# Feed-forward fed from half the rows, router in column groups, fewer operations per search round, and the last norms' factors in PSUM

**Trace summary.** One profiled execution on the slowest core, in us unless ns is written; L12 is line 12 of the kernel. 1 busy time (PEld: TensorE's weight loads), 2 busy tenths in 40 slices (PEclk: granted clock), 3 DMA queues, 4 the chain that ended last, 5 costly groups with the idle time before them and its releaser, 6 DMA issues.

```text
span 645.7 us, 11927 instructions
## 1 busy us (share of the span) xinstructions
PE 539.6 (84%) x4513; PEld 451.1 (70%) x4513; DVE 447.3 (69%) x1476; ACT 269.2 (42%) x749; POOL 166.3 (26%) x143
## 2 busy tenths in 40 slices
PE   2698995999998399699998998999838879998875
PEld 2465554999988288577787887888725668667765
DVE  2356563656658968936989889889699786057676
ACT  3354140031320042248657757856816604433330
POOL 6011014000000500505335344343416103401164
PEclk9989697999997779689999999999967979999898
DMA  8975101400000000000020030000000000000027
GB/s 179 183 157 140 39 2 39 79 1 1 1 1 2 0 1 3 0 1 2 2 59 2 1 60 1 2 18 2 2 1 1 1 1 2 1 0 2 0 51 151
DMA packets 35620, 19.14 MB, mean 30 GB/s; under 512 B 33736, under 2 KB 34056, under 8 KB 35560
## 3 DMA queue, kind: packets, MB, share of 16 engines
q1 hardware_dynamic: 34376, 17.87, 13.1%
q0 software_dynamic: 288, 0.27, 0.3%
q10 hardware_dynamic: 896, 0.20, 0.2%
HBM read 11.45 MB, written 3.21 MB: 23 GB/s over the span
## 4 chain that ended last, share of the span: by engine, by line
PE 58%; DVE 22%; ACT 12%; issue 4%; DMA 2%; SPq 1%; DVEq 0%; ACTq 0%
PE PS L655 8%; ACT XTB L991 7%; PE PS L629 7%; PE PS L647 6%; PE PS L731 6%; PE PS L869 6%; DVE POS L1326 4%; ACT UC L947 4%; PE PS L859 4%; PE PS L550 3%; PE PS L562 3%; PE PS L704 3%; PE PS L742 3%; DVE BIG L1318 2%; PE PS L539 2%
## 5 line engine op out<-in xcount | busy, mean ns | idle before, releaser
L1155 POOL TENSOR_TENSOR BIG<-BIG,XTB 112x512 f32<-112x512 f32 x56 | 71.7, 1280 | 126.0 <-ACT XTB L991 126.0
L1326 DVE BATCH_NORM_STATS2 POS<-BIG 112x6 f32<-112x64 f32 x672 | 92.9, 211 | 15.4 <-POOL BIG L1155 14.5
L991 ACT ACTIVATE XTB<-PS,ZT 112x64 f32<-112x64 f32 x448 | 96.0, 392 | 3.0 <-PE PS L655 2.6
L704 PE MATMUL PS<-IDENT,BIG 112*128 112x112 f32 x392 | 58.7, 292 | 40.4 <-DVE BIG L1370 24.5
L704 PEld LDWEIGHTS PS<-IDENT,BIG 112*128 112x128 f32 x392 | 44.9, 157 | 51.9 <-DVE BIG L1370 36.4
L947 ACT COPY UC<-PS 128x448 f32<-128x448 f32 x84 | 54.5, 726 | 57.1 <-PE PS L704 57.0
L655 PE MATMUL PS<-SWD,UC 128*112 128x128 f32 x448 | 68.2, 285 | 1.1 <-ACT XTB L991 1.1
L936 ACT ACTIVATE UC<-XS,BIAS 128x784 f32<-128x784 f32 x24 | 22.6, 947 | 94.2 <-DVE XS L1291 94.2
L655 PEld LDWEIGHTS PS<-SWD,UC 128*112 128x112 f32 x448 | 53.4, 176 | 8.1 <-ACT XTB L991 1.7
L869 PE MATMUL PS<-R,XS 128*112 128x128 f32 x448 | 55.0, 284 | 3.4 <-DVE BIG L1483 3.4
L869 PEld LDWEIGHTS PS<-R,XS 128*112 128x112 f32 x448 | 53.4, 186 | 5.7 <-issue 4.9
(11 more groups left out here) (185 smaller groups left out, 850.3 us busy)
## 6 DMA issues: line engine op xcount, KB each, us to landing
XS<-in_x SPq DMA_DIRECT2D x16, 588.0 KB
XS<-R SPq DMA_DIRECT2D x8, 448.0 KB, 8.1
out<-BIG SPq DMA_DIRECT2D x14, 196.0 KB, 3.2
POS<-in_pos SPq DMA_DIRECT2D x1, 392.0 KB, 15.7
R<-in_L_ffn_w SPq DMA_DIRECT2D x4, 64.0 KB, 2.2
out<-BIG SPq DMA_DIRECT2D x2, 112.0 KB, 2.7
out<-BIG SPq DMA_DIRECT2D x2, 84.0 KB, 2.1
CM<-in_L_attn_Dm ACTq DMA_DIRECT2D x4, 32.0 KB, 10.0
```

Of the source, the lines that this page charges most:

```text
L704: last = nc.tensor.transpose(PS[:, b + n % 2, TT * g:TT * g + TT], T[:, k, 8 * h + 2 * g:8 * h + 2 * g + 2, :], IDENT[0:TT, 0:TT])
L991: ins = nc.scalar.activation(GEL[:, n % 2, CH * b:CH * b + CH], PS[0:TT, DIRECT_BANK[u], CH * b:CH * b + CH], ACT.Gelu, bias=ZT[:, s % 2, ...
L1155: g_.tensor_tensor(tv, tv, GEL[:, u % 2, :].rearrange("p (b c) -> p b c", b=8), ALU.add).then_inc(gel_used, 1)
L1326: ins = v_.bn_stats(ST[:, h, 8 * k + b, :], src[:, k, 8 * h + b, :])
```

**Starting point.**

| | before |
|---|---|
| median of 3 runs (lowest to highest) | 649.83 us (640.79 to 650.52) |
| the profiled execution: its own time / its span | 647.63 / 645.7 us |
| TensorE, products: busy | 539.6 us (84%) |
| VectorE busy | 447.3 us (69%) |
| ScalarE busy | 269.2 us (42%) |
| GpSimd busy | 166.3 us (26%) |

**Reference program.**

```python
h = tok(x, ...)
h = h + attn(_layernorm(h), ...)
x = _layernorm(h)
weights = (jnp.einsum('bsd,do->bso', x, wr) + br)[..., 0]
k = max(1, int(0.5 * s))                       # s = 784
kk = k - 1 if k > 1 else 1
_, idx = jax.lax.top_k(weights, k)
sel_idx = idx[:, :kk]
sel = jnp.take_along_axis(x, sel_idx[:, :, None], axis=1)
y = gelu(sel @ w1 + b1) @ w2 + b2              # 64 -> 256 -> 64
y = y * w_sel[..., None]
h = h + jnp.zeros_like(x).at[batch_idx, sel_idx].set(y) + x
```

**Modification.** The first product (`up`) takes its 64 channels of one image from one half of the rows with a plain copy of `w1`, instead of a block-diagonal matrix over 128 rows; each hidden tile then holds 128 hidden channels of one image. The second product (`down`) multiplies by 64 columns instead of 128. Three PSUM banks serve the first product instead of four; the fourth holds the sums and factors of the last norms. The order on TensorE is other: pairs 0 and 1 are ahead of the transposes of the last projection, and pair 2 and the second products of pair 3 lie between the projections. The router writes four groups of 32 columns; each image then has eight neighbouring partitions. The search keeps its prefix in PSUM as a float's bits, with thresholds precomputed, and its small product now comes ahead of the piece of feed-forward. ScalarE evicts all second products; GpSimd and VectorE share the final weighting and adding, two pairs at a time.

```diff
         def up(g, q):
+                r, s = q // 2, q % 2
+                for a, rows in enumerate(halves):
+                    n = 8 * g + 2 * q + a
+                    if n >= 3:
+                        pe.wait_ge(f_ev, n - 2)
...
-                    mm(PS[:, n % 4, 0:HN], W1[:, q, :], UC[:, g, HN * s:HN * s + HN],
+                    mm(PS[:, n % 3, 0:HN], W1[rows, 128 * r:128 * r + 128], UC[rows, g, HN * s:HN * s + HN],
                        start=True, stop=True).then_inc(f_mm, 1)
...
-                    for q in range(4):
-                        last = mm(PS[0:TT, YB0 + s, 128 * (k - 4 * s):128 * (k - 4 * s) + 128],
-                                  HID[:, g % 2, q, TT * k:TT * k + TT], W2[:, q, :], start=(q == 0), stop=(q == 3))
+                    for a in range(2):
+                        c0 = 128 * (k - 4 * s) + 64 * a
+                        for r in range(2):
+                            last = mm(PS[0:TT, YB0 + s, c0:c0 + 64], HID[:, g % 2, 2 * a + r, TT * k:TT * k + TT], W2[:, r, :],
+                                      start=(r == 0), stop=(r == 1))
...
-            for g in range(FIRST):
+            for g in range(2):
                 for part in range(4):
                     pair(g, part)
-                if g == 0:
-                    transposes(5, 1)
-                    for k in range(NT):
-                        project(1, k)
+            transposes(5, 1)
+            for k in range(NT):
+                project(1, k)
+                if 1 <= k <= 4:
+                    pair(2, k - 1)
+                elif k > 4:
+                    down(3, k - 5)
             transposes(6, 1)
...
-                for g in range(NP):
-                    last = mm(PS[:, 6 + s, 0:HN], WR[:, g, :, :].rearrange("p d b -> p (d b)"), UC[:, g, HN * s:HN * s + HN],
-                              start=(g == 0), stop=(g == NP - 1))
+                for e in range(2):
+                    for j in range(HP):
+                        last = mm(PS[32 * j:32 * j + 32, 6 + s, 0:HN], WR[:, 2 * j + e, :], UC[:, 2 * j + e, HN * s:HN * s + HN],
+                                  start=(e == 0), stop=(e == 1))
...
-            for g in range(FIRST, NP):
+            for q in range(4):
+                up(HP, q)
+            for g in range(HP, NP):
                 for part in range(4):
-                    pair(g, part)
                     if r < len(RADIX):
                         radix(r)
...
+                    pair(g, part)
...
             def radix(r):
-                link(v_.tensor_tensor(KEY[:, 0:1], PREF[:, 0:1], DIG[:, r:r + 1], ALU.bitwise_or))
-                threshold(KEY[:, 0:1])
-                link(v_.tensor_scalar(JUNK, WROW, KEY[:, 3:4].bitcast(F32), 0.0, ALU.is_ge, ALU.add, accum_out=CNT[:, 0:1]))
+                    link(v_.tensor_tensor(least, BITS, DIG[:, r:r + 1], ALU.bitwise_xor))
+                link(v_.tensor_scalar(JUNK, WROW, least.bitcast(F32), 0.0, ALU.is_ge, ALU.add, accum_out=CNT[:, 0:1]))
...
             def digit(r):
                 dve.wait_ge(rad_mm, r + 1)
-                link(v_.tensor_scalar(PREF[:, 1:2], PS[:, 7, 0:1], -1.0, None, ALU.add))
-                if RADIX[r]:
-                    link(v_.tensor_scalar(PREF[:, 1:2], PREF[:, 1:2], RADIX[r], None, ALU.logical_shift_left))
-                link(v_.tensor_tensor(PREF[:, 0:1], PREF[:, 0:1], PREF[:, 1:2], ALU.bitwise_or))
...
+                    link(v_.tensor_scalar(KEY[:, 0:1], PS[:, 7, 0:1], -float(1 << RADIX[r]), None, ALU.add))
+                    link(v_.tensor_tensor(BITS, BITS, KEY[:, 0:1], ALU.bitwise_xor))
...
             def by_token(q, h, i):
-                if 1 <= q < NL or (q, h) == (NL, 0):
-                    return PS[0:TT, 6, 64 * i:64 * i + 56]
-                return NRM[:, h, i, :]
+                if q == 0:
+                    return NRM[:, h, i, :]
+                b = 6 if (q, h) <= (NL, 0) else 3
+                return PS[0:TT, b, 64 * i:64 * i + 56]
...
-            for g in range(4):
-                weighted(g)
-            y_out(LATE, 0)
-            weighted(4)
-            y_out(LATE, 1)
-            weighted(5)
-            finish(LATE)
-            for s in range(2):
-                y_out(NP - 1, s)
-                finish(NP - 1, 4 * s, 4 if s == 0 else NT)
+            for g in range(0, NP, 2):
+                weighted(g).then_inc(y_w, 1)
+                link(weighted(g + 1))
+                t = T[:, :, 2 * g + 2:2 * g + 4, :]
+                v_.tensor_tensor(t, t, RES[:, :, 2 * g + 2:2 * g + 4, :], ALU.add).then_inc(o_late, 1)
```

More of the change, by code:

```diff
@@ L51 @@
 CHECK = 3
-LATE = NP - 2
-FIRST = 3
+LATE = NP
 STEPS = 2 * NL
@@ L130, in tower @@
         RF = R[:, :, :, :].rearrange("p l q c -> p (l q c)")
-        W1 = RF[:, 0:512].rearrange("p (q m) -> p q m", q=4)
-        W2 = RF[:, 512:1024].rearrange("p (q m) -> p q m", q=4)
-        WR = RF[:, 1024:2048].rearrange("p (g d b) -> p g d b", g=NP, d=8)
+        W1 = RF[:, 0:256]
+        W2 = RF[:, 256:384].rearrange("p (r m) -> p r m", r=2)
+        WR = RF[:, 1024:1280].rearrange("p (g m) -> p g m", g=NP)
         SWS = sb("SWS", [CH, NL, LEVELS, CH])
@@ L164, in tower @@
         JUNK = CM[:, N:2 * N]
-        GTR = CM[0:NB, 2 * N:3 * N]
-        EQR = CM[0:NB, 3 * N:4 * N]
+        GTR = CM[:, 2 * N:3 * N]
+        EQR = CM[:, 3 * N:4 * N]
         KEY = sb("KEY", [128, 4], I32)
         CNT = sb("CNT", [128, 2])
-        PREF = sb("PREF", [128, 2], I32)
+        GRP = sb("GRP", [128, NB])
+        BITS = PS[:, 7, 8:9].bitcast(I32)
         WTOK = sb("WTOK", [TT, NT, NB])
@@ L183, in tower @@
         late_in = sem("late_in")
+        search_in = sem("search_in")
         mlp_in = sem("mlp_in")
@@ L377, in tower @@
                 (WG[s, :, s], w_gcn.rearrange("l c m -> c l m")), (BIAS[s, 1:4], b_gcn.rearrange("l c -> c l")),
-                (WL[s, 0, s], w_tok), (BIAS[s, 4:8], b1.rearrange("(q c) -> c q", c=64)), (BIAS[s, 9:10], wr),
+                (WL[s, 0, s], w_tok), (BIAS[s, 9:10], wr),
             ]
+        wts_loads.append((BIAS[:, 4:6], b1.rearrange("(r p) -> p r", r=2)))
         late_loads = [
-            (tri_f, c_tri), (SUMM[:, :], c_sum), (DIG[:, :], c_digit),
+            (tri_f, c_tri),
             (BROW[:, 0, :], b_tok.partition_broadcast(TT)), (BROW[:, 1, :], b_in.partition_broadcast(TT)),
@@ L487, in _ @@
                         sp.dma_start(dst, src, allow_slow_non_contiguous=True).then_inc(wts_in, 16)
+            for d in range(8):
+                sp.dma_start(DIG[d:128:8, :], c_digit[NB * d:NB * d + NB, :]).then_inc(search_in, 16)
+                sp.dma_start(SUMM[d:128:8, 128:129], c_sum[NB * d:NB * d + NB, 128:129], allow_slow_non_contiguous=True).then_inc(search_in, 16)
             for l in range(NL):
@@ L494, in _ @@
             for s in halves:
[L495 to L505, removed]
+                sp.dma_start(W1[s, :], w1).then_inc(mlp_in, 16)
+            sp.dma_start(W2[:, :, :], w2.rearrange("(r p) m -> p r m", r=2)).then_inc(mlp_in, 16)
+            for i in range(NP // 2):
+                for g, done in ((2 * i, o_done), (2 * i + 1, o_late)):
+                    sp.wait_ge(done, i + 1)
+                    for a in range(2):
+                        sp.dma_start(out_v[:, :, 2 * g + a, :], T[:, :, 2 * g + a, :]).then_inc(stored, 16)
+            sp.wait_ge(stored, 16 * NB)
         @block.tensor
@@ L695, in transposes @@
                     b = 2
-                    if r >= 5 and h == 1:
+                    if (r, h) > (NL + 1, 0):
                         b = 6
-                        pe.wait_ge(w_ev, NT * (r - 4))
+                        pe.wait_ge(w_ev, 2 * NT if (r, h) == (6, 1) else NT)
                     if k >= 2:
@@ L833, in masks @@
                 pe.wait_ge(msk_rd, 1)
-                for v, row in enumerate((WROW[0:NB, :], GTR, EQR)):
+                for v, row in enumerate((WROW, GTR, EQR)):
                     for k in range(NT):
-                        last = nc.tensor.transpose(PS[0:TT, 6, TT * v + NB * k:TT * v + NB * k + NB], row[:, TT * k:TT * k + TT],
-                                                   IDENT[0:NB, 0:NB])
+                        last = mm(PS[0:TT, 6, TT * v + NB * k:TT * v + NB * k + NB], row[:, TT * k:TT * k + TT],
+                                  IDENT[:, 0:128:8], start=True, stop=True)
                 last.then_inc(msk_mm, 1)
@@ L852, in up @@
             def up(g, q):
-                for s in range(2):
-                    n = 8 * g + 2 * q + s
-                    if n >= 4:
-                        pe.wait_ge(f_ev, n - 3)
+                r, s = q // 2, q % 2
[3 more added lines that the diff above has]
+                        pe.wait_ge(f_ev, n - 2)
                     else:
                         pe.wait_ge(tok_ev, 6 * UNITS)
-                    mm(PS[:, n % 4, 0:HN], W1[:, q, :], UC[:, g, HN * s:HN * s + HN],
+                    mm(PS[:, n % 3, 0:HN], W1[rows, 128 * r:128 * r + 128], UC[rows, g, HN * s:HN * s + HN],
```

(120 more changed lines are left out.)

**Predicted.** TensorE was taken to set the pace in most places from about 490 us on. Gains 10 (router start) + 5 (router) + 9 (rounds) - 2 (masks) + 4 (tail) = 26, plus 3 for smaller waits, gave 621 us, range 602 to 636.

**Outcome.** The kernel now needs 4.1% more time.

The changed kernel took 670.53 us, the median of 4 executions (665.86 to 673.95), against 645.31 us (640.73 to 650.52, 4 executions) of the kernel before on the same chip: a ratio of 1.0411, 95% interval 1.0279 to 1.0542. It is slower. A mean granted clock stands beside every execution: 0.856 to 0.864 for the changed kernel, 0.92 for the profiled one before. Ratios here leave out executions more than 1.5% above the fastest of the same kernel; where a kernel's executions differ by their clock, all of them are listed.

What follows compares the result with a forecast made beforehand.

Steps and rivals of the forecast that it cites:

- The first products would overlap: Feed-forward on TensorE: first products fed from 64 rows overlap, 2.7 us per pair instead of 5.3; a pair falls to 8.7.
- the 112 that the prediction called products of the convolution: Scan's convolution, already issued from 64 rows: 112 products of 112 columns in 5.61 us, 50 ns each, taken as showing overlap.
- The narrower second product would bring little: Feed-forward's second product: narrower moving side brings little, as 56 columns against 112 weight columns still cost about 120 ns each.
- The router would start 10 us earlier: Before the router: more work fits under VectorE's last norm, transposes wait less; net start about 10 us earlier.
- The delay of the last norm: Last projections on TensorE now queue behind feed-forward, delaying VectorE's last norm by some 4 us.
- The router would be shorter by 5 us, at most 8: Router, 10.81 us before: its column groups should shorten it by 5 us, bounds 0 and 8.
- The mask products would cost 2 us: After the search: the wider mask products cost 2 us.
- The tail would give 4 us: End of the kernel: VectorE and GpSimd still slow each other, 1.96 us per weighting, so only 4 us gained.
- Shorter rounds, 9 us over eleven: Search, four rounds 14.75 us before: shorter rounds, still partly bound by second-product pieces, give 9 us over eleven.
- a slower case, 655 us: Whole kernel about 655 us if half-row products serialize, pairs keep 11 us, last norm held over 15; slower given 0.03.

**Why the prediction was wrong.**

621 us was forecast, 602 to 636; 670.53 was measured. The main cause is TensorE's clock. In the changed kernel it falls from 2.4 to 1.2 GHz at 574 us, after a wait of 1.47 us for VectorE's count in the second search round, and stays there until TensorE's last product at 648 us (granted clock 0.51 on average of 75 us; 0.97 in the search of the kernel before). All four executions have a mean clock of 0.856 to 0.864. With the second products of the last four pairs alone widened from 64 to 128 columns, half of them zeros, the clock fell at the same place, was back after 3.5 us, and the kernel took 644.76 us: some 26 us less, the whole loss, for a change that adds work. With four dummy products a round (653.79 us, with some 11 us of dummies on the path) and with the first products fed from all rows (646.23 us) the clock did not fall in the search.

That is half of the miss. The other 24 us between 621 and 644.76 are gains that did not come, clock or no clock; the points below say which.

Point by point:

- *All durations were taken from rows at the full clock, and no term stood for the clock.* This is the step that failed. Each piece in the search was priced as if the clock were independent of the products; second products of 3.5 us took up to 6.1, eight records of first products 4.0 (two records are one product). From the second round to the mask products the changed kernel needs 51.3 us, with the wide second products 32.6, before the change 37.1.
- *The first products would overlap, 2.7 us a pair instead of 5.3, and a pair would fall from 11.4 to 8.7 us.* The overlap is real (the 112 that the prediction called products of the convolution are records, 56 products, which leaves its comparison as it is): with the four PSUM banks of before, eight records took 1.52 us instead of 2.63. But the change also takes a bank away, so that the fourth of each four products waits for ScalarE: 0.91, then a wait with ScalarE's 0.60, then 0.92 us, 2.5 us at full clock, 5.0 a pair. With its second products a pair still took 10.85 us at full clock (509.15 to 520.00 us). The term was mis-sized, because the banks and ScalarE were not in it. The Trainium skill's page "TensorEngine Tiling (Array Packing)", section "PSUM Bottleneck", says that tiling speeds up TensorE but not the evacuation of PSUM, which may then be the bottleneck; the trace agrees, with the numbers just given.
- *The narrower second product would bring little.* Right: 32 records take 3.1 to 3.3 us at full clock, 3.5 before. (The row that it was read from gives 130 ns a record, not 120.)
- *The router would start 10 us earlier.* It starts 2.8 us later. The transposes for the last projections stand behind pairs 0 and 1, and the projections between feed-forward pieces, on an engine that works in order: VectorE sits idle for 15.4 us before the first of them, and gets the last one at 548.4 us, 18 us later than before (530.0). The delay of the last norm had been put at 4 us and was 16 (its last factor is applied at 558.9 us, before the change at 543.1); that uses up what the transposes gain by no longer waiting for the feed-forward until 553.7 us. This is no matter of one execution: from VectorE's last step before these transposes (done at 514.1 us before, 513.3 after) to the router it took 44.8 us before and 48.2 to 49.5 us in all six profiles with the new order, though their routers start anywhere between 551.9 and 561.7 us.
- *The router would be shorter by 5 us, at most 8.* It is 8 us shorter (2.84 after 10.81): the column groups run side by side nearly four at a time.
- *The mask products would cost 2 us.* From them to the first weighting it takes 10.2 us more, 7.9 where the clock had returned in the search: 42 records over 128 partitions took 7.95 us (4.1 to 5.5 where the clock had not stayed low in the search) instead of 21 records in 1.25, and 24 records of second products stand ahead of the rank products (4.56 us).
- *The tail would give 4 us.* It costs 5.5, and 0.3 with the wide second products: the last second products run at the lower clock (56 records in 10.5 us), GpSimd adds the last bias only behind them, and its residual adds come behind that.
- *Shorter rounds, 9 us over eleven.* Four rounds took 12.2 us with the clock at 1.00, 14.75 before; that would be 7 us over eleven, of which 4.5 showed from the second round to the mask products. The term was about right where the clock held.

So even with the clock back, the kernel is as fast as the old one: 8 us gained by the router and 4.5 by the rounds, of which the step of the masks takes 8 and the later start of the router and of the first round 2. The prediction had also named a slower case, 655 us, if three things held: half-row products that run one after the other, pairs that keep their 11 us, and a last norm held up by over 15 us. The first did not occur; the pairs nearly kept their 11 us (10.85) by the wait for ScalarE, and the norm was held up by 16. So that case came close by other ways, but with the clock back it came to no loss.

What is shown is that the clock's stay at 1.2 GHz costs the 26 us, and that wider second products end it: the same fall then lasted 3.5 us. With the first products' fourth PSUM bank given back the clock also returned, after some 9 us, but less surely: four executions between 639.19 and 660.64 us. Full-row first products and dummies gave profiles in which the clock did not fall in the search at all, but TensorE's wait for the count of the second round was also shorter there (1.47 us in the changed kernel; 0.64 us and none in these two), so whether the products or the shorter wait did it is not shown. The length of the wait alone does not decide either: the kernel before waited 1.71 us twice, and its clock fell once. Why the clock stayed low for 75 us thus stays open. Both narrow products put into the old kernel gave falls that ended after 14 and 6 us (median 652.42 us), so narrow products alone are not the whole of it; with the search products standing behind the feed-forward as before the change, the same narrow products ran at clock 1.00 for 42 us in one execution (635.94 us), with a wait of 0.68 us for that count, while two others took 667 and 670 us at mean clocks of 0.86.

**What to carry to other kernels.**

A change that makes TensorE's products narrower or shallower can change the clock at which they run (here 0.51 in the search after 0.97); price it at both levels, and look in the profile for the waits after which the clock could fall and at what it then has to return over. When a rotation of buffers is shortened together with a faster producer, ask at once who empties the buffers: here the saved time became a wait for ScalarE. And an engine that works in order must not have filler work ahead of products that another engine is waiting for.

**What the runs showed of the hardware that was not expected.**

- A TensorE that the records show busy for 74.5 of 75 us was granted half its clock all that time. The Trainium skill's page "TensorE: Matmul & The Clock Gate", section "What's actually happening", says that the gate is set by how busy the engine has been recently; here the busy share alone did not tell: 99% busy went with 0.51 in the changed kernel, 99% with 1.00 in the run with dummy products.
- The same page of the Trainium skill, section "A second HAM failure mode: psum-queue depth-cycling", tells of a kernel whose cycling through PSUM banks left small idle gaps between groups of products, so that the clock went up and down. The run with the fourth bank points the same way (clock back after some 9 us), but in the changed kernel the clock did not oscillate, it stayed down.
- In all five runs on the changed kernel the clock fell at the mask products with their 16 columns or just behind them, whatever it had done in the search. With full-row first products, dummies, moved search products or four banks it then stayed low (granted clock 0.55 to 0.58 in the stretch behind), and the last 56 records of second products, 64 columns each, took 10.5 us each time; with the wide second products it was at 1.00 again from 616 us.
- One kernel, the changed one with the search products moved back, gave 635.94 and 669.57 us on the same chip, with mean clocks of 0.910 and 0.859: one median of such a kernel says little without its clocks.
